# A transformer block's attention loop: the order of every engine's work in a pair's eight steps, written anew

## The chip, the cores and the metric

One core of one Trainium2 chip. The metric is device time in microseconds (us) of one execution; "before" is the median of three runs, and a profile of one further execution gives the trace. PE is the matrix engine TensorE (PEld its weight loads), DVE is VectorE, ACT is ScalarE, POOL is GpSimd, SP is SyncE, which here only issues DMAs.

## The reference

An adaLN block: layer norm, modulated; multi-head latent attention with rotary parts; a gated residual; a second layer norm; a mixture of experts with a shared expert; a second gated residual. x is (4, 512, 256): four batches of 512 tokens.

```python
c_q  = rmsnorm(h @ Wq_down) ; q = (c_q @ Wq_up)   # 16 heads of 128, rank 48
c_kv = rmsnorm(h @ Wkv_down); k, v = c_kv @ Wk_up, c_kv @ Wv_up   # rank 64
q_rope, k_rope = rope(h @ Wq_rope), rope(h @ Wk_rope)             # 64 per head
attn = softmax((q.k + q_rope.k_rope) * scale)                     # per head, 512 x 512
x = x + ga * ((attn @ v) @ Wout)
h = layernorm(x) * (1 + cb) + sb
x = x + gb * moe(h)     # 4 of 16 experts per token, and a shared one
```

Everything is float32; the kernel reaches that precision by splitting an operand into a high part (float32r or float16) and a low part (operand minus high part), and adding three products: high by high, high by low, low by high.

## The kernel before, in words

Three stages run one behind the other: preparation (norms, latents, modulations), the attention loop, and the second norm with routing and experts. The change touches the attention loop only, and what is issued for it.

**The loop.** `Fori(0, NB)` runs over the four batches; its body is written out as 64 steps u ("units"): 16 heads of four key tiles of 128. Two heads make a pair p, so a pair takes eight steps. In step u the engines do:
- PE: `weigh_values(u)` (12 products of the exponentials with the values, L825), `score_max(u + 9)` (one product, L800, from which DVE takes row maxima ahead of time), `score(u + 3)` (three products, L814, by `mm3`, L672 to L674), then the side tasks that the plan lists for the step (`aux`, L742).
- ACT: `exponentials(u + 3)`, twice the same exponential, once as float16 high part `p_hi` (L1594) and once as float32 `p_f` (L1599).
- POOL: `low_probs(u + 3)`: `p_lo = p_f - p_hi` (L1790).
- DVE: `row_max(u + 9)` (L1240), and behind the fourth tile of a head `normalise` (L1247, L1250).

**Side tasks.** While pair p is computed, the rows of q and k of pair p + 3 (`LEAD`) are made: two rotary projections `("pr", 0)` and `("pr", 1)` of six products each, and `("kl")`, three products that take the latents to the keys. DVE multiplies each projection by cosines and sines (`turn`, L1213, L1214), POOL adds and subtracts the turned halves (`rotate`, L1766, L1767), ACT copies the key latents out (`key_latents`, L1577), and SP copies both into `rows_f` in 10 DMAs (`fill`, L517). From `rows_f` ACT makes the high part of `qk` (`high_rows`, L1586: x=1 is q and k at once over 128 rows, x=0 the other 64) and DVE the low part (`low_rows`, L1220). `("ot", p - 1)` turns the output of the pair before (four transposes; `high_outputs` on ACT, `low_outputs` on DVE), and once per two pairs `("op", g - 1, 0)` and `("op", g - 1, 1)` multiply by the output weights, 12 products each; DVE gates the result (`gated`, L1233) and POOL adds it to x (`add_rows`, L1774, L1776).

**What sets the order.** No scheduler: each engine runs its instructions in the order written, and waits on semaphores. `aux_plan` (L88) says in which step each side task stands on PE; the loops on DVE (L1283), ACT (L1623), POOL (L1807) and SP (L587) say where the others do their part. The side tasks use two PSUM banks in turn, so side task k waits until side task k - 2 has been read out (`read_out`, L377; L744 to L751). Scores too have two banks: `score(u + 3)` waits for the exponentials of u + 1. `weigh_values(u)` waits for `low_probs(u)`. `score(w)` of a new head waits for its low rows and for `shift_row`, an SP DMA that brings the row maxima into `qk`.

Two pairs, 16 steps, are the period of the loop; there are 16 such periods. In a period PE has 16 steps, four projections, two `kl`, two `ot` and two `op`.

Of the kernel before, what the change touches and what calls it, by code (L numbers as in the profile page):

```python
# [82 lines left out]
FILLS = 10  # L83
LEAD = 3
# [3 lines left out]
def aux_plan():  # L88


    at = {u: [] for u in range(UNITS)}
    for p in range(PAIRS):
        at[8 * p].append(("pr", 0, p + LEAD))
        at[8 * p + 1].append(("pr", 1, p + LEAD))
        at[8 * p + 2].append(("kl", p + LEAD))
        at[8 * p + 5].append(("ot", p - 1))
    for g in range(PAIRS // 2):
        for n in range(2):
            at[16 * g + 7 + n].append(("op", g - 1, n))
    return at  # L100
# [15 lines left out]
def program(nc, x, cT, wmod, wdn, wqup, wkup, wvup, wout, wrope, trig, eye, qnw_bc, kvw, kvw2, wgate, w13, w2,  # L116
            route, out):
    ctx = ExitStack()
    with ctx:
# [358 lines left out]
        def _(sp):  # L478
# [37 lines left out]

            def fill(i, r):  # L517

                done, z = filled[r % 2], r % 2
                for w in range(2):  # L520
                    sp.wait_ge(s_eo, 2 * pair_count(i, r) + w + 1)
                    for x in range(2):
                        for h in range(2):
                            sp.dma_start(rows_f[RD + 32 * w:RD + 32 * (w + 1), z, x, h],
                                         turns[32 * (2 * x + h):32 * (2 * x + h + 1), 0, w]).then_inc(done, 16)
                    if w == 0:
                        sp.wait_ge(s_kl, pair_count(i, r) + 1)
                        for h in range(2):
                            sp.dma_start(rows_f[SPARE:RD, z, 1, h], kl_f[h * KL:h * KL + QL]).then_inc(done, 16)

            def prepare(i, p):
                shift_row(i, 2 * p + 2)
                fill(i, p + LEAD)
                shift_row(i, 2 * p + 3)
# [52 lines left out]
            with sp.Fori(0, NB) as i:  # L587
# [4 lines left out]
                for p in range(4):  # L592
                    prepare(i, p)
                shift_row(i, 10)
                sp.wait_ge(aux_done, aux_count(i, AUX_K[("pr", 1, PAIRS - 1)]))
                stage_inputs((i + 1) % NB)
                fill(i, PAIRS - 1)
                shift_row(i, 11)
                prepare(i, 5)
                sp.wait_ge(staged_l, 16 * (i + 1))  # L600
                fill_latents(i, H)
                prepare(i, 6)
                fill_latents(i, H + 1)
                fill_latents(i, H + 2)
                prepare(i, 7)
                fill_latents(i, H + 3)
# [63 lines left out]
        def _(pe):  # L670
# [194 lines left out]
            pe.wait_ge(s_kl, LEAD)  # L865
            pe.wait_ge(spared, 4)
# [188 lines left out]
        def _(dve):  # L1055
# [226 lines left out]
            with dve.Fori(0, NB) as i:  # L1282
                for u in range(UNITS):  # L1283
                    row_max(i, u + MAX_AHEAD)
                    if u % TB in (0, 1):
                        low_rows(i, u // TB + LEAD, 1 - u % TB)
                    for t in (AUX_AT[u - 1] if u > 0 else ()):
                        if t[0] == "pr":
                            turn(i, AUX_K[t], t)
                        if t[0] == "op":  # L1290
                            gated(i, AUX_K[t], t)
                    if u % 8 == 6:
                        low_outputs(i, AUX_K[("ot", u // 8 - 1)], u // 8 - 1)
                    if u % TB == TB - 1:
                        normalise(i, u // TB)

# [251 lines left out]
        def _(act):  # L1548
# [73 lines left out]
            with act.Fori(0, NB) as i:  # L1622
                for u in range(UNITS):  # L1623
                    exponentials(i, u + AHEAD)
                    if u % TB in (0, 1):
                        high_rows(i, u // TB + LEAD, 1 - u % TB)
# [316 lines left out]
```

## Time and profile before

| what | value |
|---|---|
| median of three runs | 1330.76 us (1326.5 to 1339.27) |
| the profiled execution's own time | 1338.7 us |
| its span, first to last instruction | 1336.9 us |
| PE busy over the span | 1005.7 us |
| DVE, ACT, POOL busy | 774.0, 569.2, 671.5 us |
| mean granted clock of TensorE | 0.858 |

How to read it: the profile lists for every instruction when it ran, and for idle time of an engine what ended it. PE's instructions are pipelined, and their ends are modelled, so here starts are compared with starts. The granted clock is 1.0 at 2.4 GHz and 0.5 at 1.2 GHz. Everything in the sections below lies between 131 and 938 us of the span, the attention loop; the pieces before and after it are the other two stages.

### The profile page before, as it was taken

The page shows a single profiled execution, that of the slowest core. Times are in us where ns is not written, and L with a number is a line of the kernel's source. Part 1 is how long each engine was busy: PE and PEld are TensorE (multiplying, and loading weights), DVE is VectorE, ACT ScalarE, POOL GpSimd, SP SyncE. Part 2 cuts the span into 40 slices and gives each one's busy share as a digit, 9 for nine tenths or more (in the row PEclk, how much of TensorE's full clock was granted, in tenths as well). Part 3 has the DMA queues.
Part 4 walks back from the last instruction along what each step waited for, and adds up shares of the span by engine and source line. Part 5 has one row for each costly group of instructions (what it writes and reads, how often), then busy time and mean ns, then how long its engine had stood idle before and what let it go on. Part 6 is the DMA issues. An engine that isn't in the chain of part 4 may idle for free.

```text
span 1336.9 us, 23440 instructions
## 1 busy us (share of the span) xinstructions
PE 1005.7 (75%) x7071; PEld 811.3 (61%) x7072; DVE 774.0 (58%) x1669; ACT 569.2 (43%) x1070; POOL 671.5 (50%) x677
## 2 busy tenths in 40 slices
PE   4666797787787797787887777887354969999960
PEld 3543565565565565566655565665354968999950
DVE  5665565564465554455665555654847755666657
ACT  1212465463555454444655544655112423444420
POOL 4232465464465464455655455655405773555544
PEclk9676898998988888888988888988656988999985
DMA  5632111221411111400212400211662223333335
GB/s 183 243 131 53 39 40 28 54 54 39 127 36 31 54 46 37 137 23 23 76 30 47 143 23 23 76 29 42 221 204 82 106 106 109 119 115 117 118 112 232
DMA packets 71086, 117.17 MB, mean 88 GB/s; under 512 B 21295, under 2 KB 46262, under 8 KB 68974
## 3 DMA queue, kind: packets, MB, share of 16 engines
q1 hardware_dynamic: 64070, 98.00, 24.9%
q0 software_dynamic: 6912, 17.84, 3.7%
q8 instruction: 57, 0.93, 0.3%
q14 instruction: 47, 0.39, 0.1%
HBM read 47.43 MB, written 41.16 MB: 66 GB/s over the span
## 4 chain that ended last, share of the span: by engine, by line
issue 31%; POOL 28%; PE 24%; DVE 10%; ACT 3%; DMA 2%; SPq 1%; POOLq 1%; DVEq 0%; ACTq 0%
POOL p_lo L1790 14%; PE bank L1046 5%; POOL slots L1839 5%; PE bank L672 4%; PE bank L673 3%; PE bank L674 3%; POOL turns L1766 3%; POOL xa L1776 2%; POOL turns L1767 2%; PE bank L1018 1%; PE bank L922 1%; PE bank L800 1%; PE bank L825 1%; ACT p_f L1599 1%; PE bank L899 1%
## 5 line engine op out<-in xcount | busy, mean ns | idle before, releaser
L1790 POOL TENSOR_TENSOR p_lo<-p_f,p_hi 128x512 f16<-128x512 f32 x259 | 314.3, 1219 | 197.7 <-ACT p_f L1599 196.3
L1594 ACT ACTIVATE p_hi<-bank,log_up 128x512 f16<-128x512 f32 x259 | 178.9, 691 | 392.3 <-PE bank L674 390.9
L1240 DVE TENSOR_REDUCE nmax<-bank 128x1 fp32r<-128x512 f32 x265 | 181.6, 687 | 183.8 <-PE bank L800 182.0
L1220 DVE TENSOR_TENSOR qk<-rows_f,qk 128x512 fp32r<-128x512 f32 (+1 forms) x134 | 131.3, 980 | 179.8 <-ACT qk L1586 179.2
L1599 ACT ACTIVATE p_f<-bank,log_up 128x512 f32<-128x512 f32 x259 | 177.9, 687 | 0.0
L825 PEld LDWEIGHTS bank<-vals,p_hi 128*128 128x128 f16 x2048 | 118.6, 102 | 85.1 <-issue 58.3
L800 PE MATMUL bank<-qk 128*128 128x512 f32 x265 | 164.4, 623 | 7.0 <-DVE nmax L1240 4.2
L825 PE MATMUL bank<-vals,p_hi 128*128 x2048 | 150.3, 202 | 17.4 <-POOL p_lo L1790 17.4
L825 PE MATMUL bank<-vals,p_lo 128*128 x1024 | 130.1, 200 | 0.0
L672 PE MATMUL bank<-h_st,wr_hi 128*128 128x512 f32 x140 | 68.9, 492 | 78.5 <-DVE turns L1214 67.8
L672 PE MATMUL bank<-qk 128*128 128x512 f32 x259 | 111.1, 429 | 0.9 <-issue 0.6
L673 PE MATMUL bank<-qk 128*128 128x512 f32 x259 | 110.2, 426 | 0.0
L674 PE MATMUL bank<-qk 128*128 128x512 f32 x259 | 108.3, 418 | 0.0
L1839 POOL DMA_INDIRECT slots<-h,slot_i x64 | 68.3, 1067 | 70.0 <-DVE slot_i L1426 50.8
L825 PEld LDWEIGHTS bank<-vals,p_lo 128*128 128x128 f16 x1024 | 102.0, 102 | 0.2
L1774 POOL TENSOR_TENSOR idle<-mhalf 128x1 f32<-128x1 f32 x34 | 6.6, 193 | 173.3 <-DVE y_gate L1233 173.2
L672 PE MATMUL bank<-w_hi,x_hl 128*128 (+1 forms) x224 | 85.5, 382 | 6.7 <-DVE x_hl L1455 6.6
L800 PEld LDWEIGHTS bank<-qk 128*128 128x128 f32 x265 | 82.2, 311 | 11.7 <-DVE nmax L1240 7.0
L1853 POOL DMA_INDIRECT parts<-h,sel_i x80 | 79.6, 995 | 18.8 <-POOL idle L1852 14.7
L672 PEld LDWEIGHTS bank<-h_st,wr_hi 128*128 128x128 f32 x140 | 31.9, 228 | 90.0 <-DVE turns L1214 75.8
L1586 ACT ACTIVATE qk<-rows_f 128x512 fp32r<-128x512 f32 (+1 forms) x134 | 84.8, 633 | 1.7
L672 PE MATMUL bank<-mout,oT 128*128 128x256 f32 x136 | 43.9, 323 | 53.8 <-DVE y_gate L1233 28.8
(233 smaller groups left out, 2298.7 us busy)
## 6 DMA issues: line engine op xcount, KB each, us to landing
rows_f<-turns SPq DMA_DIRECT2D x280, 64.0 KB, 2.0
slots<-pad SPq DMA_DIRECT2D x4, 2880.0 KB, 11.7
h<-slots SPq DMA_DIRECT2D x80, 144.0 KB, 2.1
w_hi<-parts SPq DMA_DIRECT2D x16, 512.0 KB, 7.5
rows_f<-kl_f SPq DMA_DIRECT2D x70, 96.0 KB, 2.4
w_raw<-in_w SPq DMA_DIRECT2D x4, 1408.0 KB, 11.4
h_st<-h_dram SPq DMA_DIRECT2D x4, 1024.0 KB, 7.2
qk<-lat_st SPq DMA_DIRECT2D x20, 192.0 KB, 3.5
```

Of the source, the lines that this page charges most:

```text
L672: pe.matmul(dst, l_hi, r_hi, start=start, stop=False)
L673: pe.matmul(dst, l_hi, r_lo, start=False, stop=False)
L674: return pe.matmul(dst, l_lo, r_hi, start=False, stop=stop)
L800: pe.matmul(max_bank[q % 2][:], qk[:, s % RING, 0, 0, :].rearrange("k (p t) -> k t p", t=TB)[:, q, :], qk[:, s % RING, 1, 0, :], start=Tru ...
L825: mm = pe.matmul(out_bank[s % 2][:, q * VW:(q + 1) * VW], p[:, c, tok], vals[:, bass.ds(i * TB + c, 1), a, :].rearrange("p t n -> p (t n)" ...
L1220: dve.tensor_tensor(qk[rows, s % RING, x, 1, :], rows_f[rows, (s // 2) % 2, x, s % 2, :], qk[rows, s % RING, x, 0, :].bitcast(F32), ALU.su ...
L1240: dve.tensor_reduce(nmax[:, k % MAXES:k % MAXES + 1], max_bank[q % 2][:], AX_X, ALU.max, negate=True)\
L1586: act.activation(qk[rows, s % RING, x, 0, :], rows_f[rows, (s // 2) % 2, x, s % 2, :], ACT.Copy).then_inc(s_hi, 1)
L1594: act.activation(p_hi[:, u % TB, :], score_bank[u % 2][:], ACT.Exp, bias=log_up[:, 0:1], scale=SCALE)
L1599: act.activation(p_f[:, u % 2, :], score_bank[u % 2][:], ACT.Exp, bias=log_up[:, 0:1], scale=SCALE)\
L1790: pool.tensor_tensor(p_lo[:, u % TB, :], p_f[:, u % 2, :], p_hi[:, u % TB, :], ALU.subtract).then_inc(s_pl, 1)
L1839: pool.indirect_dma_start(slots, bass.IndirectOffsetOnAxis(ap=slot_i[:, t, r:r + 1], axis=0), h2[:, t, :], None).then_inc(sent, 16)
```

## The change

The same instructions on every engine, in another order, and with two functions cut in two (`rotate` by its half w, `fill` into `fill_part` and `fill_rest`). Within a period of 16 steps, u counted from an even pair's first step:

| task | before | after |
|---|---|---|
| PE `pr 0`, `pr 1` | steps 0, 1 | steps 0, 3 |
| PE `kl`, `ot` | steps 2, 5 | steps 6, 5 |
| PE `op 0`, `op 1` (once in 16) | steps 7, 8 | steps 7, 12 |
| DVE `turn` of `pr 0`, `pr 1` | one step later, behind that step's `row_max` and `low_rows` | step 3, first and last thing |
| DVE `low_rows` x=1, x=0 (every head) | steps 0, 1 of four | steps 1, 2 of four |
| DVE `gated` 0, 1 | steps 8, 9, behind `low_rows` | step 8 at its end, step 13 at its start |
| ACT `high_rows` x=1, x=0 | behind the exponentials of steps 0, 1 | both in step 0, ahead of and behind its exponentials |
| ACT `key_latents`, `high_outputs` | steps 3, 5, behind the exponentials | steps 7, 6, ahead of them |
| POOL `rotate` | both halves in step 2 | w=0 at the end of step 3, w=1 at the start of step 7 |
| POOL `add_rows` 0, 1 | steps 7, 8, behind `low_probs` | steps 9, 13, ahead of `low_probs` |

```diff
+OUT_AT = (7, 12)
     for p in range(PAIRS):
         at[8 * p].append(("pr", 0, p + LEAD))
-        at[8 * p + 1].append(("pr", 1, p + LEAD))
-        at[8 * p + 2].append(("kl", p + LEAD))
+        at[8 * p + 3].append(("pr", 1, p + LEAD))
         at[8 * p + 5].append(("ot", p - 1))
+        at[8 * p + 6].append(("kl", p + LEAD))
     for g in range(PAIRS // 2):
         for n in range(2):
-            at[16 * g + 7 + n].append(("op", g - 1, n))
+            at[16 * g + OUT_AT[n]].append(("op", g - 1, n))
...
+            def fill_part(i, r, w):
+                sp.wait_ge(s_eo, 2 * pair_count(i, r) + w + 1)
+                for x in range(2):
+                    for h in range(2):
+                        sp.dma_start(rows_f[RD + 32 * w:RD + 32 * (w + 1), r % 2, x, h],
+                                     turns[32 * (2 * x + h):32 * (2 * x + h + 1), 0, w]).then_inc(filled[r % 2], 16)
+            def fill_rest(i, r):
+                sp.wait_ge(s_kl, pair_count(i, r) + 1)
+                for h in range(2):
+                    sp.dma_start(rows_f[SPARE:RD, r % 2, 1, h], kl_f[h * KL:h * KL + QL]).then_inc(filled[r % 2], 16)
+                fill_part(i, r, 1)
...
+                for p in range(PAIRS):
+                    shift_row(i, 2 * p + 2)
+                    if p == 4:
+                        sp.wait_ge(aux_done, aux_count(i, AUX_K[("pr", 1, PAIRS - 1)]))
+                        stage_inputs((i + 1) % NB)
...
+                    fill_part(i, p + LEAD, 0)
...
+                    shift_row(i, 2 * p + 3)
+                    fill_rest(i, p + LEAD)
...
                 for u in range(UNITS):
+                    p = u // 8
+                    if u % 8 == 3:
+                        turn(i, AUX_K[("pr", 0, p + LEAD)], ("pr", 0, p + LEAD))
+                    if u % 8 == 6:
+                        low_outputs(i, AUX_K[("ot", p - 1)], p - 1)
+                    if u % 16 == 13:
+                        gated(i, AUX_K[("op", u // 16 - 1, 1)], ("op", u // 16 - 1, 1))
                     row_max(i, u + MAX_AHEAD)
-                    if u % TB in (0, 1):
-                        low_rows(i, u // TB + LEAD, 1 - u % TB)
-                    for t in (AUX_AT[u - 1] if u > 0 else ()):
-                        if t[0] == "pr":
-                            turn(i, AUX_K[t], t)
-                        if t[0] == "op":
-                            gated(i, AUX_K[t], t)
-                    if u % 8 == 6:
-                        low_outputs(i, AUX_K[("ot", u // 8 - 1)], u // 8 - 1)
+                    if u % TB in (1, 2):
+                        low_rows(i, u // TB + LEAD, 2 - u % TB)
                     if u % TB == TB - 1:
                         normalise(i, u // TB)
+                    if u % 8 == 3:
+                        turn(i, AUX_K[("pr", 1, p + LEAD)], ("pr", 1, p + LEAD))
+                    if u % 16 == 8:
+                        gated(i, AUX_K[("op", u // 16 - 1, 0)], ("op", u // 16 - 1, 0))
...
+                    if u % TB == 0:
+                        high_rows(i, u // TB + LEAD, 1)
...
                     exponentials(i, u + AHEAD)
...
+                    if u % TB == 0:
+                        high_rows(i, u // TB + LEAD, 0)
...
+                    if u % 8 == 7:
+                        rotate(i, u // 8 + LEAD, 1)
+                    if u % 16 in (9, 13):
+                        add_rows(i, ("op", u // 16 - 1, u % 16 // 13))
                     low_probs(i, u + AHEAD)
-                    if u % 8 == 2:
-                        rotate(i, u // 8 + LEAD)
...
+                    if u % 8 == 3:
+                        rotate(i, u // 8 + LEAD, 0)
```

The same in the instructions. On DVE before, step 9 of a period (nmax: a row maximum; qk<-rows_f: low rows; turns: a projection times cosines and sines; y_gate: the gating; line numbers of the kernel before):

```order
L1239 REGISTER_ALU
L1240 TENSOR_REDUCE nmax<-bank 128x1 [waits s_mm]
L1219 REGISTER_ALU
L1220 TENSOR_TENSOR qk<-rows_f,qk 64x512 [waits s_hi]
L1212 REGISTER_ALU [waits filled1]
L1213 TENSOR_TENSOR turns<-bank,trig_s 128x512 [waits aux_done]
L1214 TENSOR_TENSOR turns<-bank,trig_s 128x512
L1230 REGISTER_ALU
L1232 REGISTER_ALU [waits aux_done]
L1233 TENSOR_TENSOR y_gate<-bank,gate 128x512 [waits s_x]
```

The first projection is read out behind the low rows of the same step, which wait for ACT (`s_hi`). On DVE after, step 3 of a pair (line numbers of the changed kernel, 2 higher here):

```order
L1214 REGISTER_ALU [waits filled0]
L1215 TENSOR_TENSOR turns<-bank,trig_s 128x512 [waits aux_done]
L1216 TENSOR_TENSOR turns<-bank,trig_s 128x512
L1241 REGISTER_ALU
L1242 TENSOR_REDUCE nmax<-bank 128x1 [waits s_mm]
L1249 RECIPROCAL rinv<-bank 128x4 [waits s_pv]
L1252 TENSOR_TENSOR o_tok<-bank,rinv 128x4x64 [waits s_rinv]
L1214 REGISTER_ALU
L1215 TENSOR_TENSOR turns<-bank,trig_s 128x512 [waits aux_done]
L1216 TENSOR_TENSOR turns<-bank,trig_s 128x512
```

Both projections are now read out in one step, three steps after the first was made, and no low rows stand in that step.

On POOL before, the end of step 7 and step 8 (p_lo: low part of the exponentials; idle and xa: `add_rows`):

```order
L1790 TENSOR_TENSOR p_lo<-p_f,p_hi 128x512 [waits s_exp]
L1772 REGISTER_ALU
L1773 REGISTER_ALU [waits s_yg]
L1774 TENSOR_TENSOR idle<-mhalf 128x1 [waits s_x]
L1776 ISA
L1776 TENSOR_TENSOR xa<-xa,y_gate 128x512
L1789 REGISTER_ALU
L1790 TENSOR_TENSOR p_lo<-p_f,p_hi 128x512 [waits s_exp]
L1774 TENSOR_TENSOR idle<-mhalf 128x1 [waits s_x,s_yg]
L1776 ISA
L1776 TENSOR_TENSOR xa<-xa,y_gate 128x512
```

Here the low parts of steps 8 and 9 stand behind waits for the gating. On POOL after, steps 7 to 9:

```order
L1773 TENSOR_TENSOR turns<-turns 128x512 [waits s_turn]
L1795 REGISTER_ALU
L1796 TENSOR_TENSOR p_lo<-p_f,p_hi 128x512 [waits s_exp]
L1795 REGISTER_ALU
L1796 TENSOR_TENSOR p_lo<-p_f,p_hi 128x512 [waits s_exp]
L1778 REGISTER_ALU
L1779 REGISTER_ALU [waits s_yg]
L1780 TENSOR_TENSOR idle<-mhalf 128x1 [waits s_x]
L1782 ISA
L1782 TENSOR_TENSOR xa<-xa,y_gate 128x512
L1795 REGISTER_ALU
L1796 TENSOR_TENSOR p_lo<-p_f,p_hi 128x512 [waits s_exp]
```

One addition to x stands there instead of two, one step behind the gating that it waits for, and one half of the rotary sums has come between.

## Rows read from the trace of the kernel before

**Rows 1.** The page: busy time of each engine, its share of the span, instructions.

```profile
PE 1005.7 (75%) x7071; PEld 811.3 (61%) x7072; DVE 774.0 (58%) x1669; ACT 569.2 (43%) x1070; POOL 671.5 (50%) x677
```

**Rows 2.** Stretches: PE, PEld, DVE, ACT, POOL busy us (count); clock, DMA share, GB/s.

```profile
131.00:937.00 806.00, 644.55 (x5087) 492.21 (x5086) 441.36 (x700) 423.20 (x704) 433.27 (x385) 0.89 0.20 52
173.00:214.00 41.00, 33.35 (x297) 25.62 (x295) 24.43 (x40) 26.47 (x44) 24.58 (x21) 1.00 0.16 37
```

**Rows 3.** Waits of PE in 131:937: waited for, us in total, times, longest.

```profile
PE bank L672 <- DVE turns L1214: 90.2, 32, 4.1
PE bank L672 <- DVE y_gate L1233: 28.8, 16, 1.8
PE bank L672 <- DVE oT L1225: 20.1, 16, 1.3
PE bank L825 <- POOL p_lo L1790: 17.4, 19, 3.3
```

**Rows 4.** Timeline, step 9 of a period: start, us, engine, line [idle before].

```profile
463.38 0.40 PE L674 MATMUL bank<-qk 128*128 128x512 f32 x1
...
465.10 0.63 ACT L1586 ACTIVATE qk<-rows_f 64x512 fp32r<-64x512 f32 x1
465.76 0.69 DVE L1220 TENSOR_TENSOR qk<-rows_f,qk 64x512 fp32r<-64x512 f32 x1 [2.17 <-ACT qk L1586]
...
467.82 0.80 PE L672 MATMUL bank<-h_st,wr_hi 128*128 128x512 f32 x1 [4.05 <-DVE turns L1214]
```

**Rows 5.** Timeline of PE where it waits for nothing, at full clock.

```profile
474.34 0.59 PE L800 MATMUL bank<-qk 128*128 128x512 f32 x1
475.84 0.59 PE L800 MATMUL bank<-qk 128*128 128x512 f32 x1
...
484.20 0.39 PE L672 MATMUL bank<-h_st,wr_hi 128*128 128x512 f32 x1
485.61 0.20 PE L825 MATMUL bank<-vals,p_hi 128*128 x1
...
498.91 0.60 PE L775 MATMUL bank<-ident,o_tok 128*128 128x128 f32 x4
499.34 0.19 PE L825 MATMUL bank<-vals,p_hi 128*128 x1
...
503.92 0.35 PE L672 MATMUL bank<-mout,oT 128*128 128x256 f32 x1 [1.18 <-DVE oT L1225]
505.43 0.20 PE L825 MATMUL bank<-vals,p_hi 128*128 x1
```

**Rows 6.** Timeline of POOL and DVE where low parts of both overlap.

```profile
478.29 4.36 POOL L1790 TENSOR_TENSOR p_lo<-p_f,p_hi 128x512 f16<-128x512 f32 x3
...
485.75 1.16 POOL L1790 TENSOR_TENSOR p_lo<-p_f,p_hi 128x512 f16<-128x512 f32 x1 [0.45 <-ACT p_f L1599]
486.22 1.23 DVE L1220 TENSOR_TENSOR qk<-rows_f,qk 128x512 fp32r<-128x512 f32 x1 [1.41 <-ACT qk L1586]
```

**Rows 7.** By line: count | busy us, mean ns | idle before.

```profile
L1766 POOL TENSOR_TENSOR turns<-turns 128x512 f32<-128x512 f32 x35 | 45.2, 1292 | 24.2 <-DVE turns L1214 24.2
...
L1776 POOL TENSOR_TENSOR xa<-xa,y_gate 128x512 f32 x32 | 41.0, 1280 | 0.0
```

**Rows 8.** DMA issues in 131:937: KB each, median us to landing.

```profile
rows_f<-turns SPq DMA_DIRECT2D x254, 64.0 KB, 2.0
slots<-pad SPq DMA_DIRECT2D x3, 2880.0 KB, 11.9
...
h_st<-h_dram SPq DMA_DIRECT2D x4, 1024.0 KB, 7.2
...
qk<-nmax SPq DMA_DIRECT2D x63, 2.0 KB, 1.9
```

**Rows 9.** Timeline of PE where the loop goes from one batch to the next.

```profile
537.18 0.20 PE L825 MATMUL bank<-vals,p_hi 128*128 x1 [3.31 <-POOL p_lo L1790]
...
541.05 0.59 PE L672 MATMUL bank<-h_st,wr_hi 128*128 128x512 f32 x1 [1.69 <-issue]
```

More of the change, by code:

```diff
@@ L515, in stage_latents @@
                              lat_dram[bass.ds(b, 1)].rearrange("b p n -> p b n")).then_inc(staged_l, 16)
-            def fill(i, r):
[L519 to L534, printed above, removed]
+            def fill_part(i, r, w):
[9 more added lines that the diff above has]
+                fill_part(i, r, 1)
+            def fill(i, r):
+                fill_part(i, r, 0)
+                fill_rest(i, r)
             def fill_latents(i, s):
@@ L591, in _ @@
                 stage_latents((i + 1) % NB, (i + 1) % 2)
[L592 to L606, printed above, removed]
+                for p in range(PAIRS):
[3 more added lines that the diff above has]
+                        stage_inputs((i + 1) % NB)
+                    if p == 6:
+                        sp.wait_ge(staged_l, 16 * (i + 1))
+                        fill_latents(i, H)
+                    if p == 7:
+                        fill_latents(i, H + 2)
+                    fill_part(i, p + LEAD, 0)
+                    if p >= 6:
+                        fill_latents(i, H + 2 * p - 11)
+                    shift_row(i, 2 * p + 3)
+                    fill_rest(i, p + LEAD)
                 sp.dma_start(slots[bass.ds(i * (PADS * P), PADS * P)].rearrange("(s p) n -> p s n", p=P),
@@ L865, in _ @@
             pe.wait_ge(s_kl, LEAD)
+            pe.wait_ge(s_turn, 2 * LEAD)
             pe.wait_ge(spared, 4)
@@ L1761, in _, with rotate @@
             inverse_norms(1)
-            def rotate(i, r):
+            def rotate(i, r, w):
                 pool.wait_ge(s_turn, 2 * pair_count(i, r) + 2)
-                pool.tensor_tensor(turns[:, 0, 0], turns[:, 0, 0], turns[:, 1, 0], ALU.subtract).then_inc(s_eo, 1)
-                pool.tensor_tensor(turns[:, 0, 1], turns[:, 0, 1], turns[:, 1, 1], ALU.add).then_inc(s_eo, 1)
+                pool.tensor_tensor(turns[:, 0, w], turns[:, 0, w], turns[:, 1, w], ALU.add if w else ALU.subtract).then_inc(s_eo, 1)
             def add_rows(i, t):
@@ L1796, in _ @@
             key_rows()
-            rotate(None, 0)
+            rotate(None, 0, 0)
+            rotate(None, 0, 1)
             spare_rows(0)
-            rotate(None, 1)
+            rotate(None, 1, 0)
+            rotate(None, 1, 1)
             pool.wait_ge(m_mm, 4)
             spare_rows(1)
-            rotate(None, 2)
+            rotate(None, 2, 0)
+            rotate(None, 2, 1)
             pool.memset(oT[:, 0].bitcast(F32), 0.0).then_inc(spared, 1)
@@ L1807, in _ @@
                 for u in range(UNITS):
+                    if u % 8 == 7:
+                        rotate(i, u // 8 + LEAD, 1)
+                    if u % 16 in (9, 13):
+                        add_rows(i, ("op", u // 16 - 1, u % 16 // 13))
                     low_probs(i, u + AHEAD)
-                    if u % 8 == 2:
-                        rotate(i, u // 8 + LEAD)
-                    for t in AUX_AT[u]:
-                        if t[0] == "op":
-                            add_rows(i, t)
+                    if u % 8 == 3:
+                        rotate(i, u // 8 + LEAD, 0)
             def second_deviations(n, tiles):
```

10 lines of the change are left out of this document (3 added, 7 removed).

## The prediction

> **What bounds the kernel now.** First the page: PE is the busiest engine, but at 75% of the span it is not full, and no other engine passes 58% [rows 1]. Then the stretches: the attention loop takes 806 us of the span; in it DVE, ACT and POOL are busy 441, 423 and 433 us, so none of them is the bound, and the mean granted clock is 0.89 [rows 2]. Third, what PE waits for in the loop: 90.2 us for `turn`, 28.8 for `gated`, 20.1 for `low_outputs`, 17.4 for `low_probs`, together 156.5 us, in about a hundred pieces [rows 3]. Three of the four are read-outs of a side task's bank. The loop is thus bound by PE together with the way from one of its products, over another engine, back to it.
>
> The timeline of one such wait shows the way [rows 4]. PE's last score product starts at 463.38; ACT makes the two exponentials, and only then, at 465.10, the high rows; DVE's low rows wait for these until 465.76; behind them stand the two products of `turn`; PE starts the next projection at 467.82, after 4.05 us of nothing. The projection to be read out had long been made: it waited because the low rows of the same step stood ahead of it on DVE [first order piece].
>
> A wait of this length costs twice: in 41 us whose gaps stay short the granted clock is 1.00, while over the loop it is 0.89 [rows 2], and the products behind the 4.05 us run at half clock (a first product of 0.80 us there, 0.39 us in full flow) [rows 4, 5].
>
> **What a period would take if PE never waited.** All from starts of PE at full clock [rows 5]. A step without a side task: 475.84 - 474.34 = 1.50 us. A projection: 485.61 - 484.20 = 1.41. An `ot`: 499.34 - 498.91 = 0.43. An `op`: 505.43 - 503.92 = 1.51. A `kl` is three products where a projection is six, so I take half, 0.70. Sixteen steps 24.0, four projections 5.64, two `kl` 1.40, two `ot` 0.86, two `op` 3.02: **34.9 us** a period, against (806 - 21)/16 = 49 now (the 21 is what the three jumps between batches cost, below).
>
> **The change part by part: does each wait go?** No instruction is added or taken away, so the busy sums stay; I follow the new order through a period, counted from the start of step 0 on PE, PE's pieces at the durations above, DVE's at 0.69 us and its low rows at 1.23, ACT's two exponentials at 1.3 and its copies at 0.63, POOL's low parts at 1.16 and its other operations at 1.3 [rows 4, 6, 7]. Each position is an estimate by these.
> - `turn`. Side task k waits for the read-out of k - 2. `pr 0` ends at 3.0; DVE reads it in step 3 at about 7.5 to 8.8, and the `ot` that needs it stands at 11.8. `pr 1` runs from 7.4 to 9.0; DVE reads it by 11.5; the `kl` that needs it stands at 13.75. In the second pair `pr 0` is out by 26.4 and `op 1` needs it at 27.75. The 90.2 us go. Next late there is `op 1`, by 1.3 us of room.
> - `gated`. `op 0` ends at 17.6, is out by 19.8, and needed at 24.85 (`pr 1` of the second pair). `op 1` ends at 29.35, is out by 30.2, needed at 32.65. The 28.8 us go.
> - `low_outputs`. `ot` ends at 12.4; ACT copies it by 14.0, ahead of its exponentials, DVE takes the low part by 14.6; `op 0` needs it at 15.95. The 20.1 us go, with 1.3 us of room.
> - `low_probs`. POOL no longer waits for the gating ahead of low parts [second order piece]. What it does between them now are four rotary halves of 1.29 us and two additions of 1.28, with a small operation ahead of each [rows 7]. The narrow places: low part 7 is done at 13.7 to 14.2 behind the first rotary half and needed at 14.45; low part 16 at 34.0 to 34.5 behind the second addition, needed at 34.85. Elsewhere there are over 1.2 us of room. Of the 17.4 us, 3.3 at each jump stay.
> - SP. The copies of w=1 are issued only behind step 7, from about 17.9 to 20.3, and land 2.0 us after issue [rows 8], by about 22.3. DVE's `turn` of the next pair waits for them at 25.1, and in the second pair (41.2 against 42.5) there is 1.3 us of room. Behind the wait stand `row_max` and so PE. The row maxima of a head, 1.9 us to landing [rows 8], leave SP between the two halves of the copies and are there 3 us early. The 1 MB load of the next batch's inputs, 7.2 us [rows 8], now starts behind step 35 instead of 33: from 9.1 to 16.3 of its period, needed by `pr 0` at 18.95.
>
> DVE, ACT and POOL carry 441/16 = 27.6, 26.5 and 27.1 us a period [rows 2] and would have to fit into 34.9. They do, but low parts on DVE and POOL hinder each other: a `low_probs` that should take 1.16 us is lengthened (three took 4.36), and the low rows take 1.23 us instead of 0.69 [rows 4, 6]. So a lost 0.45 to 0.54 us at each narrow place is the known price, 0 to 1 us a period; I take **0.5 us**, halfway. Bounds of what a period loses: nothing below PE's 34.9, and above, one operation of 1.3 us per pair wholly on the path [rows 7], 2.6 us.
>
> The Trainium skill (SBUF — State Buffer, "Who interferes with whom") goes further: a VectorE operation with both inputs in SBUF and a GpSimd operation that reads SBUF exclude each other, and the second to start stands still until the first is finished. No row here shows a low row that lost the whole 1.16 us; by the rule the time would be that of rival A.
>
> **The jumps between batches.** 3.31 us, then 1.69 us of issue, with the products slow behind it [rows 9]: 5 us of gaps and about 2 us of slow clock, 7 us, three times, and not touched by the order. The 2.88 MB `pad` transfer, 11.9 us [rows 8], starts about 1.5 us later against the jump, and the row maxima of the next batch's third head may be caught behind it: 0 to 2 us; I take 1. Together 24 us.
>
> **The sum.** 16 x (34.9 + 0.5) + 24 = 566 + 24 = 590 us for the loop, instead of 806: 216 us less. As a check from the other side: the waits that go are 156.5 - 3 x 3.3 = 147 us, and at a mean clock of 0.89 some 22% of 806 us, 177 us, ran at half clock; taken over the busy share of 80% that is about 70 us of products' time given back; 217. The profiled execution took 1338.7 us, so 1338.7 - 216 = 1123; the median of the runs is 7.9 us lower, so **1115 us**.
>
> **The rivals.**
> - A, the narrow places. Each time a low row of DVE and a low part of POOL meet, one loses the whole 1.16 us of the other and not the 0.45 to 0.54 of the rows: DVE then carries up to 27.6 + 8 x 0.6 = 32.4 us a period, nearly as full as PE and with waits of its own on top, and POOL's two narrow places are missed each time. I put that at 3 us a period. For it: the lengthened low parts [rows 6]. Against: they cost half of that. 1115 + 16 x 3 = 1163. This is what the rule of the Trainium skill named above would make here.
> - B, the clock does not recover: waits vanish, but it stays at 0.89. Then a period's 34.9 us become 39.2, and 1115 + 16 x 4.3 = 1184. Against it stand the 41 us at 1.00 [rows 2].
> - C, the change doesn't do what it says: the wait moves from the banks to the way score, exponential, low part, weigh. That way takes about 2.6 us (from the score's end at 463.78 to 465.10 for the exponentials [rows 4], 1.16 for the low part [rows 6], the rest for handing over, an estimate) and two steps without a side task 3.0 us; a loss of 0.2 us in each of 256 steps would make 51 us: 1166.
> - D, slower: the copies of w=1 come too late for the next pair's `turn`, and DVE, with every row maximum behind it, holds PE. The room is 1.3 us in every second pair and about 3 us in the others; each us beyond that costs PE one. It outweighs the gain only from 216/32 = 6.75 us a pair, so from copies that land about 9 us later than now. With 10 us later: 1331 + 32 x (7.9 - 6.75) = about 1368. Only the 1 MB load and `pad` are that long in the queue [rows 8], once a batch each.
>
> **How the numbers follow.** Forecast (1092 to 1140, a period of 34.5 to 36.9) 0.70; A 0.13; C 0.07; B 0.04; D 0.02; something between 1184 and no change, unnamed, 0.04. From 1092 (no loss at the narrow places, and jumps that hide part of their 24 us) to 1175, past A and C, 8 in 10 and some more are held. A measurement of this kernel tells about 1% from no change. Faster by over 1%: forecast, A, B, C and most of the unnamed, 0.95; within 1%: 0.02; slower by over 1%: 0.03.
>
> **What would show it.** In the profile after: the loop's stretch shrinks to about 590 us with a clock of 0.97 or more; PE's waits for `turn`, `gated` and `low_outputs` fall from 139 us to under 10; periods of 35 to 36 us; the jumps still show 3.3 and 1.7 us; stages outside the loop are unchanged. Wrong it would be if PE's waits for `p_lo` grew past 17 us (A), if the exponentials' own way showed as many small waits (C), if the clock stayed near 0.89 without waits (B), or if DVE's `turn` waited for `rows_f` DMAs (D).

## The result, and the profile after

The changed kernel takes **1112.28 us**, median of ten runs (1110.45 to 1113.56), against 1334.31 for ten runs of before: ratio 0.8335, 95% interval 0.8315 to 0.8356. The profiled execution took 1111.08 us, its span 1109.3. In what follows line numbers are those of the changed kernel (`weigh_values` L826, `score_max` L801, `turn` L1215 and L1216, `low_rows` L1222, `low_probs` L1796, `rotate` L1773, `add_rows` L1782); the lines shown of another run bear the numbers of that run's own kernel, which differ by a few.

First the page after: busy time, which answers to [rows 1], and the shares of the engines in the chain of work that ended last.

```profile
PE 925.3 (83%) x7071; PEld 775.2 (70%) x7072; DVE 784.0 (71%) x1669; ACT 571.0 (51%) x1070; POOL 687.7 (62%) x677
...
PE 70%; DVE 11%; POOL 8%; issue 5%; DMA 4%; ACT 1%; SPq 1%; POOLq 0%; DVEq 0%; ACTq 0%
```

PE now carries most of the chain itself. Before, the same line was:

```profile
issue 31%; POOL 28%; PE 24%; DVE 10%; ACT 3%; DMA 2%; SPq 1%; POOLq 1%; DVEq 0%; ACTq 0%
```

The stretches, with the columns of [rows 2]: the loop after, and the same 41 us as there.

```profile
131.00:709.00 578.00, 565.45 (x5071) 456.57 (x5070) 451.87 (x701) 424.45 (x702) 447.73 (x383) 0.98 0.28 73
...
173.00:214.00 41.00, 41.00 (x388) 33.27 (x386) 33.71 (x54) 31.58 (x54) 32.86 (x29) 1.00 0.24 66
```

The loop's 806 us have become 578, PE is busy in 98% of them, and the clock has gone from 0.89 to 0.98. What is outside of the loop has not moved: 1338.7 - 806 = 533 us before, 1111.1 - 578 = 533 now. All of PE's waits in the loop (128 to 709), answering to [rows 3] ("issue" is a wait for nothing that the profile shows):

```profile
PE bank L826 <- issue: 5.4, 2, 2.7
PE bank L673 <- issue: 2.6, 3, 1.1
PE bank L673 <- DMA qk<-nmax: 2.2, 2, 1.9
PE bank L826 <- DVE o_tok L1252: 1.9, 1, 1.9
PE bank L673 <- ACT p_f L1605: 0.6, 1, 0.6
```

The four waits of [rows 3], 156.5 us, are gone, and what is left, 12.7 us, lies nearly all at the three jumps between batches or in the steps behind them. Away from them a period takes 34.81 to 34.89 us from start to start of PE's first product. How the order does it is seen in step 3 of a pair, timeline of PE and DVE:

```profile
206.56 0.40 PE L673 MATMUL bank<-h_st,wr_hi 128*128 128x512 f32 x1
...
206.82 0.69 DVE L1215 TENSOR_TENSOR turns<-bank,trig_s 128x512 f32<-128x512 f32 x1
...
207.43 0.68 DVE L1216 TENSOR_TENSOR turns<-bank,trig_s 128x512 f32<-128x512 f32 x1
...
209.17 0.68 DVE L1215 TENSOR_TENSOR turns<-bank,trig_s 128x512 f32<-128x512 f32 x1
209.77 0.68 DVE L1216 TENSOR_TENSOR turns<-bank,trig_s 128x512 f32<-128x512 f32 x1
```

PE starts the second projection at 206.56 with no idle time ahead of it; DVE reads out the first from 206.82, three steps after it was made, and the second from 209.17, soon after its last product. In [rows 4] the same kind of product began after 4.05 us of nothing.

The jump, timeline of PE, answering to [rows 9]:

```profile
271.63 0.20 PE L826 MATMUL bank<-vals,p_hi 128*128 x1 [2.73 <-issue]
...
274.44 0.58 PE L673 MATMUL bank<-h_st,wr_hi 128*128 128x512 f32 x1 [0.77 <-issue]
```

Measured as the last period of a batch and the first of the next, less two of 34.85, the three jumps cost 7.2, 8.2 and 7.0 us, slow clock included.

### The profile page after: what moved, and what is told of

It is laid out like the page before. It is cut to its first block, busy times and chain, and to the rows that moved or that the text cites. A ratio compares the mean times of both kernels' runs of the same rounds, so it can differ in the third digit from the quotient of the medians.

```text
span 1109.3 us, 23444 instructions
## 1 busy us (share of the span) xinstructions
PE 925.3 (83%) x7071; PEld 775.2 (70%) x7072; DVE 784.0 (71%) x1669; ACT 571.0 (51%) x1070; POOL 687.7 (62%) x677
## 4 chain that ended last, share of the span: by engine, by line
PE 70%; DVE 11%; POOL 8%; issue 5%; DMA 4%; ACT 1%; SPq 1%; POOLq 0%; DVEq 0%; ACTq 0%
PE bank L673 13%; PE bank L674 13%; PE bank L675 13%; PE bank L801 10%; PE bank L826 8%; PE bank L1048 6%; POOL slots L1849 6%; PE bank L1020 2%; PE bank L924 2%; PE bank L901 1%; PE bank L776 1%; DMA qk<-nmax 1%; DVE h L1546 1%; DVE h L1541 1%; DVE nmax L1242 1%
## 5 line engine op out<-in xcount | busy, mean ns | idle before, releaser
L1796 POOL TENSOR_TENSOR p_lo<-p_f,p_hi 128x512 f16<-128x512 f32 x259 | 318.8, 1237 | 99.1 <-ACT p_f L1605 97.9
L801 PE MATMUL bank<-qk 128*128 128x512 f32 x265 | 158.9, 602 | 6.0 <-DVE nmax L1242 3.7
L826 PEld LDWEIGHTS bank<-vals,p_hi 128*128 128x128 f16 x2048 | 110.7, 98 | 63.3 <-issue 40.5
L1222 DVE TENSOR_TENSOR qk<-rows_f,qk 128x512 fp32r<-128x512 f32 (+1 forms) x134 | 149.2, 1113 | 2.1
L826 PE MATMUL bank<-vals,p_hi 128*128 x2048 | 140.3, 195 | 7.2 <-issue 5.4
L1773 POOL TENSOR_TENSOR turns<-turns 128x512 f32<-128x512 f32 x70 | 96.9, 1385 | 52.1 <-DVE turns L1216 52.1
L826 PE MATMUL bank<-vals,p_lo 128*128 x1024 | 122.3, 194 | 0.0
L673 PE MATMUL bank<-qk 128*128 128x512 f32 x259 | 103.6, 400 | 3.0 <-DMA qk<-nmax 2.2
L675 PE MATMUL bank<-qk 128*128 128x512 f32 x259 | 104.2, 402 | 0.0
L674 PE MATMUL bank<-qk 128*128 128x512 f32 x259 | 103.8, 401 | 0.0
L826 PEld LDWEIGHTS bank<-vals,p_lo 128*128 128x128 f16 x1024 | 97.0, 97 | 0.4
L673 PE MATMUL bank<-w_hi,x_hl 128*128 (+1 forms) x224 | 85.2, 380 | 7.1 <-DVE x_hl L1461 6.5
L801 PEld LDWEIGHTS bank<-qk 128*128 128x128 f32 x265 | 81.8, 309 | 9.1 <-DVE nmax L1242 4.9
L1048 PE MATMUL bank<-w_p,gT 88*128 x320 | 82.4, 380 | 0.3 <-DVE gT L1532 0.3
L674 PE MATMUL bank<-w_lo,x_hl 128*128 (+1 forms) x224 | 73.8, 330 | 0.0
L675 PE MATMUL bank<-w_hi,x_hl 128*128 (+1 forms) x224 | 73.7, 329 | 0.0
```

The source lines that it names most:

```text
L673: pe.matmul(dst, l_hi, r_hi, start=start, stop=False)
L674: pe.matmul(dst, l_hi, r_lo, start=False, stop=False)
L675: return pe.matmul(dst, l_lo, r_hi, start=False, stop=stop)
L801: pe.matmul(max_bank[q % 2][:], qk[:, s % RING, 0, 0, :].rearrange("k (p t) -> k t p", t=TB)[:, q, :], qk[:, s % RING, 1, 0, :], start=Tru ...
L826: mm = pe.matmul(out_bank[s % 2][:, q * VW:(q + 1) * VW], p[:, c, tok], vals[:, bass.ds(i * TB + c, 1), a, :].rearrange("p t n -> p (t n)" ...
L1048: mm = pe.matmul(y_bank[j % 2][:, 0:D], gT[:, j % 2, h, :], w2_s[:, bass.ds(expert, 1), h, :].rearrange("p a n -> p (a n)"), start=(h == 0 ...
```

## The experiments

Three theories. **T1**: before, the read-outs of the side tasks' banks stood on DVE behind low rows that wait for ACT, and PE paid for it; after, the loop is bound by PE's products and three jumps. **T2**: it was POOL, whose additions to x waited for the gating with the low parts queued behind them. **T3**: after, DVE and POOL are nearly as full as PE, so that little room is left.

**Read-outs first, nothing else.** Before, with DVE's loop of `turn` and `gated` moved ahead of `row_max` and `low_rows`; all steps stay.

```diff
                 for u in range(UNITS):
-                    row_max(i, u + MAX_AHEAD)
-                    if u % TB in (0, 1):
-                        low_rows(i, u // TB + LEAD, 1 - u % TB)
                     for t in (AUX_AT[u - 1] if u > 0 else ()):
...
+                    row_max(i, u + MAX_AHEAD)
+                    if u % TB in (0, 1):
+                        low_rows(i, u // TB + LEAD, 1 - u % TB)
```

> The kernel before, with one thing changed: on DVE the read-outs of projections and the gating stand first in their step, ahead of the row maximum and the low rows, in the same steps as before. Theory 1 (PE stands because a made product is read out behind low rows that wait for ACT): nearly all of the 119 us of waits for turn and gated go and the clock comes back; the wait for low_outputs (1.2 us a period) and some for low parts stay, so a period is 36.5 to 37.5 us and the time 1135 to 1160 us. Theory 2 (POOL's additions, which wait for the gating, hold the low parts back): little changes on POOL's side, 1280 us or more.

Measured 1151.61 us, ratio 0.8646 (0.8551 to 0.8740): 180 us off by one engine's order within its steps. PE's two largest waits in the loop; those for `turn` and `gated` are gone:

```profile
PE bank L825 <- POOL p_lo L1790: 25.5, 34, 3.2
PE bank L672 <- DVE oT L1225: 6.7, 16, 0.5
```

**Only `turn` first.** The same with `gated` left behind the low rows (behind that stays `if t[0] == "op"`).

```diff
                 for u in range(UNITS):
+                    for t in (AUX_AT[u - 1] if u > 0 else ()):
+                        if t[0] == "pr":
+                            turn(i, AUX_K[t], t)
                     row_max(i, u + MAX_AHEAD)
...
                     for t in (AUX_AT[u - 1] if u > 0 else ()):
-                        if t[0] == "pr":
-                            turn(i, AUX_K[t], t)
```

> The kernel before with the read-outs of the projections alone first in their step on DVE; the gating stays behind the low rows. Against e1_readout_first (1152 us) the wait of op 1 for the gating stays, 1.8 us a period and some slow clock: 1180 to 1205 us. If the gating costs nothing by itself: 1150 to 1160 us. If it was the main part: over 1250 us.

1208.87 us, 0.9082 (0.9055 to 0.9109), a little above what was expected. PE's two largest waits in the loop:

```profile
PE bank L672 <- DVE y_gate L1233: 38.1, 32, 1.8
PE bank L825 <- POOL p_lo L1791: 36.4, 43, 3.3
```

So the place of `turn` is worth 122 us and that of `gated` 57 more, although [rows 3] show `gated` with 28.8 us of waits only: once PE no longer waits for `turn`, it waits for `gated` 32 times in the loop instead of 16. It also waits longer for low parts, 36.4 us against 25.5 with the gating in front.

**Only the steps.** PE's side tasks in the steps of the changed kernel, with SP's new order; DVE, ACT and POOL follow the rule of before: a read-out one step behind its product and behind that step's low rows (so `turn` stands in steps 1 and 4 and not twice in step 3), low rows in steps 0 and 1 of a head's four, high rows behind the exponentials, additions to x behind the low parts of steps 7 and 12, both rotary halves in step 4.

```diff
                 for u in range(UNITS):
...
                     row_max(i, u + MAX_AHEAD)
-                    if u % TB in (1, 2):
-                        low_rows(i, u // TB + LEAD, 2 - u % TB)
+                    if u % TB in (0, 1):
+                        low_rows(i, u // TB + LEAD, 1 - u % TB)
+                    for t in (AUX_AT[u - 1] if u > 0 else ()):
...
+                    exponentials(i, u + AHEAD)
+                    if u % TB in (0, 1):
+                        high_rows(i, u // TB + LEAD, 1 - u % TB)
...
-                    if u % 8 == 3:
+                    if u % 8 == 4:
                         rotate(i, u // 8 + LEAD, 0)
+                        rotate(i, u // 8 + LEAD, 1)
+                    for t in AUX_AT[u]:
+                        if t[0] == "op":
+                            add_rows(i, t)
```

> The changed kernel's steps for the side tasks on PE, but inside each step the order of the kernel before on DVE, ACT and POOL (read-outs behind row maxima and low rows, high rows and copies behind the exponentials, additions behind the low parts, both rotary halves in step 4). Theory 1: with the tasks apart the late read-out is in time all the same; op 0 still waits about 0.6 us for low_outputs: a period of 35.3 to 36.5 us, 1118 to 1140 us. Rival (it is the order inside a step that counts): the waits of before come back, over 1200 us.

1226.13 us, 0.9205 (0.9108 to 0.9302): 86 us and more above the expected. The steps alone give 105 us, the order on DVE alone 180, both with the rest 222: they take away largely the same waits. Two ways were overlooked. The first is in the timeline of DVE and PE:

```profile
205.56 1.24 DVE L1222 TENSOR_TENSOR qk<-rows_f,qk 128x512 fp32r<-128x512 f32 x1 [1.82 <-ACT qk L1588]
206.72 0.68 DVE L1215 TENSOR_TENSOR turns<-bank,trig_s 128x512 f32<-128x512 f32 x1
207.32 0.67 DVE L1216 TENSOR_TENSOR turns<-bank,trig_s 128x512 f32<-128x512 f32 x1
...
208.06 0.66 PE L776 MATMUL bank<-ident,o_tok 128*128 128x128 f32 x4 [1.41 <-DVE turns L1216]
```

`pr 1` stands three steps later, but the low rows of a head's first step stand ahead of its `turn` again, wait 1.82 us for ACT, and the `ot` behind waits for `turn`: in all 22.5 us of waits in 16 places. The second way makes PE's largest wait in this run, with its timeline on POOL and PE:

```profile
PE bank L826 <- POOL p_lo L1790: 34.6, 31, 2.4
```

```profile
238.74 0.19 POOL L1774 TENSOR_TENSOR idle<-mhalf 128x1 f32<-128x1 f32 x1 [3.48 <-DVE y_gate L1235]
...
241.35 0.20 PE L826 MATMUL bank<-vals,p_hi 128*128 x1 [1.42 <-POOL p_lo L1790]
```

The gating stands behind low rows, POOL's first addition waits 3.5 us for it, and the low part of step 11, next on POOL, comes 1.4 us late: 22.9 of the 34.6 us lie in that step, once in each period. This is what T2 describes, so it does cost PE time in this order.

**POOL's additions later.** Before, with `add_rows` in steps 10 and 12, ahead of the low parts: what T2 makes the cause, alone.

```diff
                 for u in range(UNITS):
+                    if u % 16 in (10, 12):
+                        add_rows(i, ("op", u // 16 - 1, u % 16 // 12))
                     low_probs(i, u + AHEAD)
...
-                    for t in AUX_AT[u]:
-                        if t[0] == "op":
-                            add_rows(i, t)
```

> The kernel before, with POOL's two additions to x moved from steps 7 and 8 behind the low parts to steps 10 and 12 ahead of them; nothing else. Theory 1: PE waits for low parts for 17.4 us in all, so at most 20 us faster, 1310 to 1335 us. Theory 2 (the additions hold the low parts and with them everything): under 1250 us.

1392.23 us, 1.0452 (1.0351 to 1.0552): slower. POOL's waits for the gating, before 171.5 us in the loop, are gone, and nothing is gained:

```profile
POOL idle L1774 <- DVE y_gate L1233: 171.5, 32, 6.7
```

So T2 falls as the cause in the kernel before, and so does T1's number here. In the kernel before none of PE's 17.4 us of waits for low parts [rows 3] stood right behind an addition: 9.2 lie at the jumps and 8.2 in step 14, behind the rotary halves. At steps 7 and 8 the additions had stood beside waits of PE; later they stand ahead of low parts that PE needs. PE's wait for `p_lo` becomes 39.7 us, of which 26.0 lie in step 15, a place that is new.

```profile
PE bank L672 <- DVE turns L1214: 96.4, 32, 4.5
PE bank L825 <- POOL p_lo L1790: 39.7, 33, 3.1
```

That is 22 of some 60 us. The waits for `turn`, for `gated` and for "issue" have grown too, and the clock is 0.87; how the rest comes about was not followed up.

**POOL's new order undone** in the changed kernel: both rotary halves in step 4, additions behind the low parts of steps 8 and 13.

```diff
-                    if u % 8 == 7:
-                        rotate(i, u // 8 + LEAD, 1)
-                    if u % 16 in (9, 13):
-                        add_rows(i, ("op", u // 16 - 1, u % 16 // 13))
                     low_probs(i, u + AHEAD)
-                    if u % 8 == 3:
+                    if u % 8 == 4:
                         rotate(i, u // 8 + LEAD, 0)
+                        rotate(i, u // 8 + LEAD, 1)
+                    if u % 16 in (8, 13):
+                        add_rows(i, ("op", u // 16 - 1, u % 16 // 13))
```

> The changed kernel with POOL's order as before in kind: both rotary halves together, in step 4, and the additions behind the low parts of steps 8 and 13. By the walk every low part is still in time (the nearest, low part 8, by 0.6 us and low part 16 by 0.5): 1110 to 1120 us. If splitting the rotary halves is what makes POOL fit: over 1135 us.

1119.02 us, 0.8407 (0.8376 to 0.8439): some 7 us above the changed kernel. The period grows by 0.23 us, in step 7, which makes 4 us; the rest lies behind the jumps. With everything else in its new order, POOL's place in the change is small.

**ACT's new order undone** in the changed kernel: the exponentials first in every step, then one high row operation each in steps 0 and 1.

```diff
                 for u in range(UNITS):
-                    if u % TB == 0:
-                        high_rows(i, u // TB + LEAD, 1)
+                    exponentials(i, u + AHEAD)
+                    if u % TB in (0, 1):
+                        high_rows(i, u // TB + LEAD, 1 - u % TB)
...
-                    exponentials(i, u + AHEAD)
-                    if u % TB == 0:
-                        high_rows(i, u // TB + LEAD, 0)
```

> The changed kernel with ACT's order inside the steps as before (high rows behind the exponentials of steps 0 and 1, key latents and the outputs' high part behind those of steps 7 and 6). By the walk only op 0 of the first pair comes late, 0.65 us behind low_outputs, with DVE behind it: 0.5 to 1.5 us a period, 1120 to 1137 us. If ACT's order decides nothing: 1110 to 1116 us. If it is a main part of the gain: over 1150 us.

1153.37 us, 0.8665 (0.8640 to 0.8690): 41 us above the changed kernel, more than expected. The period is 37.25 us. Part of the waits comes from `score_max`, which reads high rows ahead of time and so is the first to need them:

```profile
PE bank L673 <- DVE oT L1227: 9.7, 16, 0.7
...
PE bank L801 <- DVE nmax L1242: 7.1, 12, 0.6
PE bank L801 <- ACT qk L1592: 6.3, 32, 0.3
```

Many small waits: from start to start, step 0 of a period is 0.8 us longer, step 7 0.9, and steps 3 and 11 0.4 each. SP's new order, the copies of the two rotary halves issued apart, was not undone by itself; what it is worth is not shown.

**Less for PE to do, after and before.** In both kernels a score's third product is left out (the keys' low part by the queries' high part), 0.23 us of PE in each of 256 steps, 59 us in all if no step waits (an estimate; in the run on the changed kernel the steps without waits are 0.23 to 0.24 us shorter).

```diff
-                mm3(score_bank[w % 2][:], qk[:, s % RING, 1, 0, tok], qk[:, s % RING, 1, 1, tok],
-                    qk[:, s % RING, 0, 0, :], qk[:, s % RING, 0, 1, :], True, True).then_inc(s_score, 1)
+                pe.matmul(score_bank[w % 2][:], qk[:, s % RING, 1, 0, tok], qk[:, s % RING, 0, 0, :], start=True, stop=False)
+                pe.matmul(score_bank[w % 2][:], qk[:, s % RING, 1, 0, tok], qk[:, s % RING, 0, 1, :], start=False, stop=True)\
+                    .then_inc(s_score, 1)
```

In the changed kernel:

> The changed kernel without the third product of every score (high part of q by low part of k's side is left out), so PE has 256 x 0.23 = 59 us less to do and nobody else has. Theory 1 (after the change PE's own work alone sets the loop): 1053 to 1065 us. Theory 3 (DVE and POOL are as good as full, 28.7 and 28.4 us of 34.85 a period, and would hold PE at once): less than 20 us faster, 1092 us or more.

In the kernel before:

> The kernel before without the third product of every score (left out as in e3_after_two_products), 59 us of PE work less at full clock. Theory 1 says that before, PE's stretches and the ways over DVE stand one behind the other, so that less PE work comes out of the time wherever PE does not wait: 1260 to 1300 us, far more than the 9 us in the changed kernel. Rival (before, other engines' loads set the period and PE merely waits): under 20 us, 1312 us or more.

After: 1103.58 us, 0.8285 (0.8203 to 0.8367), about 9 us less. The period is 33.73 instead of 34.85, 18 us in all, where 3.7 us less work would have allowed 31.15; and the jumps take 30 us instead of 22, as a score behind each waits longer for its row maxima. Waits of PE in its loop:

```profile
PE bank L827 <- POOL p_lo L1797: 32.8, 28, 2.9
PE bank L815 <- DMA qk<-nmax: 15.7, 3, 6.2
```

The low parts behind POOL's rotary half and behind its addition are late at once: steps 6 and 15 take 3 us each, and the room that POOL leaves PE is only 1.1 us a period. T3 fits, T1's number for this run does not: PE's products set the period, but POOL would hold PE almost at once. Before: 1319.24 us, 0.9912 (0.9883 to 0.9940), 12 us less. This misses T1's number too and falls where its rival had put it. The waits take back what PE saves (first the stretch of the loop, then its waits; `turn` goes from 90.2 to 94.0, `p_lo` from 17.4 to 28.3, [rows 3]):

```profile
131.00:917.00 786.00, 598.56 (x4818) 452.54 (x4816) 444.95 (x701) 421.73 (x703) 430.64 (x383) 0.88 0.21 54
```

```profile
PE bank L672 <- DVE turns L1215: 94.0, 32, 4.1
...
PE bank L826 <- POOL p_lo L1791: 28.3, 31, 3.4
```

PE is busy 46 us less, and the loop of this execution is 20 us shorter than the one profiled before; the waits for `low_outputs` and for the row maxima (20.1 to 23.3 and 0.3 to 8.3 us) take back the rest. DVE, ACT and POOL are each busy for little more than half of that loop, so it is not their load, as the rival had it, that holds PE. So before, the period was set by the ways around over ACT, DVE and POOL, and PE's products mostly lay beside them.

**One operation more on POOL** in the changed kernel, 1.3 us in every pair, at the narrow place behind step 3 (it doubles a part of `turns` after its last use, so no value that is read changes).

```diff
                         rotate(i, u // 8 + LEAD, 0)
+                        pool.tensor_tensor(turns[:, 1, 0], turns[:, 1, 0], turns[:, 1, 0], ALU.add)
```

> The changed kernel with one more POOL operation of 1.3 us behind the first rotary half in step 3 of every pair (it adds a turned half to itself after its last use, so nothing in the result changes). Theory 1 (the walk by the rows was right that low part 7 of the first pair has 0.25 to 0.75 us of room, and that the second pair has more than 1.3): PE loses 0.6 to 1.05 us a period, 10 to 17 us in all: 1121 to 1130 us, with the wait in front of step 7. If the room is larger everywhere: 1110 to 1116 us. If POOL is full all through the period: 1.3 us at both places, 1150 us.

1138.07 us, 0.8524 (0.8483 to 0.8565): above the expected. The period grows by 1.75 us: about 0.8 at step 6 and 0.9 at step 15, where the second pair's delay is passed on through low part 15 and the addition to low part 16. The delay at step 6, in the timeline:

```profile
215.63 1.49 POOL L1824 TENSOR_TENSOR turns<-turns 128x512 f32<-128x512 f32 x1
217.08 2.28 POOL L1796 TENSOR_TENSOR p_lo<-p_f,p_hi 128x512 f16<-128x512 f32 x2
...
218.29 0.20 PE L826 MATMUL bank<-vals,p_hi 128*128 x1 [0.69 <-POOL p_lo L1796]
```

Both narrow places are where the walk put them, with about 0.4 to 0.5 us of room each (1.3 us less what PE loses there).

**What the jumps cost.** Three versions of the changed kernel: the 2.88 MB `pad` transfer cut into five pieces behind the first five `fill_rest`; the four batches written out instead of `Fori` on all five engines; both.

```diff
-                sp.dma_start(slots[bass.ds(i * (PADS * P), PADS * P)].rearrange("(s p) n -> p s n", p=P),
-                             pad[:].unsqueeze(1).to_broadcast([P, PADS, XW])).then_inc(padded, 16)
+                    if p < 5:
+                        sp.dma_start(slots[bass.ds((i * 5 + p) * (4 * P), 4 * P)].rearrange("(s p) n -> p s n", p=P),
+                                     pad[:].unsqueeze(1).to_broadcast([P, 4, XW])).then_inc(padded, 16)
...
```

```diff
-            with pe.Fori(0, NB) as i:
+            for i in range(NB):
...
```

> The changed kernel with the 2.88 MB pad transfer of a batch cut into five, one behind each of the first five pairs, in place of one at the batch's end. If the row maxima of a batch's third head are caught behind it in the queue (0.9, 3.1 and 0.7 us more in step 5 behind the three jumps), these go and the jumps take 15 to 18 us in all, not 22: 1105 to 1109 us. Rival (the slow steps 5 come from the slow clock behind a jump): 1111 to 1114 us.

> The changed kernel with the four batches written out one behind the other on every engine, in place of the loop of four. If the jump itself costs PE its 3.3 and 1.7 us and the slow clock behind them: three jumps' 22 us less what pad keeps, 1092 to 1100 us. Rival (the gaps are instruction supply that the written-out form meets too): 1110 to 1115 us.

> Both: the batches written out and pad in pieces. If the two costs are separate, every period of the loop takes 34.85 us and the whole 22 us go: 1088 to 1094 us. If without the jump pad's place is worth more (the next batch starts sooner), the difference to the written-out form alone is over 5 us.

In pieces: 1107.77 us (1104.02 to 1109.49), 0.8298 (0.8258 to 0.8339), as expected. Written out: 1115.51, 0.8354 (0.8313 to 0.8395), no gain, against expectation. Both: **1088.85 us** (1087.37 to 1089.17), 0.8149 (0.8109 to 0.8188), the fastest of all, as expected. Why unrolling alone gives nothing, timeline of SP's queue and PE behind the first batch:

```profile
272.84 0.58 SPq L609 DMA_DIRECT2D slots<-pad  x1
...
277.05 1.24 SPq L552 DMA_DIRECT2D qk<-nmax  x1
...
284.97 0.77 PE L673 MATMUL bank<-qk 128*128 128x512 f32 x1 [5.55 <-issue]
```

Without the jump the row maxima of the new batch's third head are issued 4.2 us behind `pad`. They land 7.8 us after their issue instead of 1.9 [rows 8], and the score that needs them starts 0.1 us later; the trace puts this wait down to "issue". With the jump, step 5 behind it takes only 2.6 to 5.0 us where 1.9 is usual, and without it 8.8 to 10.8; the pause had hidden most of that. In pieces step 5 takes 1.9 us again. With both edits the loop is one stretch of PE work:

```profile
131.00:688.00 557.00, 557.00 (x5086) 451.95 (x5085) 453.77 (x701) 424.73 (x704) 449.50 (x384) 1.00 0.30 80
```

## Why the prediction was right, and where its steps were off

- **The floor of a period** was forecast as 34.9 us from start-to-start times of PE; it is 34.81 to 34.89, and the version without jumps runs at it from end to end.
- **The waits for `turn`, `gated`, `low_outputs`** go, as the walk through the period had it. That the read-outs' place behind the low rows is the larger part was not said as a size; the runs give 180 of 222 us for that alone. The walk itself is not safe in other orders: for the steps alone it missed the `ot` behind a late `turn` and the low part behind an addition that waits for a late gating.
- **The narrow places** of POOL exist, with 0.5 us of room, but the **allowance of 0.5 us a period** was too much: nothing is lost there. That is 8 us too high.
- **The jumps** cost 22.4 us instead of 24. The row maxima behind `pad` were given 1 us of them each; taking `pad` apart brings about 4.5 us for three (run ranges don't overlap, the intervals of the ratios do), and the steps 5 behind the jumps show the same 4.5. The jumps themselves, put at 21, thus take some 18: the two errors partly cancel.
- **The clock** recovers to 0.98, and to 1.00 where there are no jumps: rival B is out.
- **From the profiled execution to the median.** 1123 was forecast for a profiled execution, and 1111.1 came; then 7.9 us were taken off because before's profiled run lay so far above its median. After's lies 1.2 below its own. This step was wrong; it made up for most of the 12 us by which the loop had been put too long (8 the allowance, 1.6 the jumps, the rest outside and rounding). That 1115 and 1112 are so close is partly luck: two errors in opposite directions.
- **"PE together with the way"** as the bound of before was right about the waits, but not in the sense that PE's products and the ways simply add: with 59 us of products less, before gained 12.
- **Rival A** had a real mechanism and too high a price. Low rows and POOL's operations do hold each other up, as the timeline of after shows:

```profile
214.59 1.17 POOL L1796 TENSOR_TENSOR p_lo<-p_f,p_hi 128x512 f16<-128x512 f32 x1
214.71 1.60 DVE L1222 TENSOR_TENSOR qk<-rows_f,qk 64x512 fp32r<-64x512 f32 x1
215.72 1.73 POOL L1773 TENSOR_TENSOR turns<-turns 128x512 f32<-128x512 f32 x1
...
220.85 1.29 POOL L1782 TENSOR_TENSOR xa<-xa,y_gate 128x512 f32 x1
...
221.06 1.64 DVE L1222 TENSOR_TENSOR qk<-rows_f,qk 128x512 fp32r<-128x512 f32 x1
```

A low row that starts 0.2 us into an addition ends 0.56 us after it: it stood for nearly the whole of it. It was the same before: the low row of [rows 6] starts 0.47 us into a low part and ends 0.54 us after it, and all 99 low rows of that trace that start inside an operation of POOL end 0.55 to 0.63 us after its end. So the prediction misread the 0.45 to 0.54 us as half of a price: they are what was left of the other operation, which depends on when the low row starts. The prediction's 3 us a period did not come: DVE's whole loop has grown by 11 us only (441 to 452), and the held operations are not those that PE waits for.
- **Rival C** would have shown many small waits for the exponentials; there is one of 0.6 us. **Rival D**: DVE has no wait for `rows_f` worth a row. Neither happened.

## What to carry to other kernels

An operation that only reads out a bank belongs on its in-order engine ahead of one that must wait for another engine, not behind it; look there first, before moving work between steps. Judge a new order against the sum of the bounding engine's start-to-start times, and count each wait that goes by what is late next: the parts of a change that each give 105 and 180 us can give 222 together. Cut a long transfer on a queue that also carries small urgent ones, and do it before removing the pause that hides it.

## What the runs showed of the hardware that was not expected

- A DVE operation with both inputs in SBUF that starts behind a POOL operation can lose most of that operation's time: 1.64 us instead of 0.69 behind an addition of 1.29, and the rotary half that starts 0.6 us ahead of a low row's end takes 1.73 us instead of 1.29. This is what the Trainium skill says (SBUF — State Buffer, "Who interferes with whom"): of such a pair the second to start stands still until the first is finished. These rows agree with it to about 0.15 us.
- A 2 KB transfer issued 4.2 us behind one of 2.88 MB on the same queue landed only 7.8 us after its issue, where 1.9 is the median [rows 8]; with the large one in five pieces of 576 KB (3.3 us to landing each, median) no such wait is left.
